# Seven instead of five of the sixteen readouts on GpSimd, another order of rows, and 43 routed tiles

### What is the reference?

```python
def step(h, inputs):                     # the scan, 128 channels x 16 states
    dt_t, B_t, C_t, u_t = inputs
    dA = jnp.exp(dt_t[:, :, None] * A)
    h = dA * h + (dt_t * u_t)[:, :, None] * B_t[:, None, :]
    y = jnp.einsum('bdn,bn->bd', h, C_t)
    return (h, y)
...
logits = xf @ router_w.T                 # the experts of layer 0: 2 of 8 per token
top_vals, top_idx = jax.lax.top_k(logits, TOP_K)
for e in range(N_EXPERTS):
    h = jax.nn.silu(xf @ w_gate[e]) * (xf @ w_up[e])
    out = out + comb[:, e:e + 1] * (h @ w_down[e])
out = out + jax.nn.silu(xf @ sg) * (xf @ su) @ sd
```

### What does the change do?

GpSimd reads out items 0, 2, 5, 6, 9, 10, 13 in place of 1, 4, 7, 10, 13. VectorE keeps the pairs (3,4), (7,8), (11,12), (14,15) and the single item 1; it had five pairs and a single. The rows of `rep` lie as dt, dt·u, dt, dt·u, ..., B, C, B, C, ... in place of four rows of each kind, and so dt and dt·u of a channel are stored to DRAM as one contiguous piece. `last` and `u` get a row pitch of 464 elements (`u` begins two elements in), and `hcp` has four slots in place of five. The routed tiles are 43 in place of 44, with the loops of the expert stage unrolled for an odd count.

```diff
+STEP = TC + 2
-ON_POOL = (1, 4, 7, 10, 13)
+ON_POOL = (0, 2, 5, 6, 9, 10, 13)
-HCP, HCD = 5, 2 * PAIR_SLOTS
+HCP, HCD = 4, 2 * PAIR_SLOTS
+def dt_row(i):
+    return 2 * (i % NG)
+def dtu_row(i):
+    return 2 * (i % NG) + 1
+def b_row(i):
+    return 2 * NG + 2 * (i // NG)
+def c_row(i):
+    return 2 * NG + 2 * (i // NG) + 1
-RTILES = TOPK[0] * B * HW // P + NE
+RTILES = TOPK[0] * B * HW // P + NE - 1
-        u, sz = sb("u", [P, UBUFS, TC]), sb("sz", [P, UBUFS, TC])
+        u, sz = sb("u", [P, UBUFS, STEP])[:, :, STEP - TC:STEP], sb("sz", [P, UBUFS, TC])
-        hcp, last = sb("hcp", [P, HCP, TC]), sb("last", [P, NP_, TC])
+        hcp, last = sb("hcp", [P, HCP, TC]), sb("last", [P, NP_, STEP])
-                    rows = half_rows.rearrange("o (d w q) n -> q (o d) w n", w=2, q=NG)[q]
+                    rows = half_rows.rearrange("o (d q w) n -> q (o d) w n", w=2, q=NG)[q]
...
-                        pool.tensor_tensor(hcp[:, (NP_ * k + n) % HCP, :], last[:, n, :], rep[:, first + 3 * NG + i // NG, :],
+                        pool.tensor_tensor(hcp[:, (NP_ * k + n) % HCP, :], last[:, n, 0:TC], rep[:, first + c_row(i), :],
                                            ALU.mult).then_inc(hcp_ready, 1)
...
-                        pool.tensor_tensor(dbu[:, i % 4, :], rep[:, first + NG + i % NG, :], rep[:, first + 2 * NG + i // NG, :],
+                        pool.tensor_tensor(dbu[:, i % 4, :], rep[:, first + dtu_row(i), :], rep[:, first + b_row(i), :],
                                            ALU.mult).then_inc(dbu_ready, 1)
...
-                        c_rep = rep[:, c_rows + i // NG:c_rows + (end - 1) // NG + 1, :]
+                        c_rep = rep[:, first + c_row(i):first + c_row(end - 1) + 1:2, :]
```

More of the change, by code:

```diff
@@ L91 @@
 CAP_TILES = -(-CAP // P)
-assert RTILES % 2 == 0 and STILES % 2 == 0 and B * HW % P == 0
+assert RTILES % 2 == 1 and STILES % 2 == 0 and B * HW % P == 0
 ROUND = 1.5 * 2.0 ** 23
@@ L662, in _ @@
                             act.wait_ge(hc_ready, START + ND * chunk + ON_DVE.index(LAST_OF[free]) + 1)
-                        nc.scalar.activation(state[:, state_bank(k, i), 0:TC], rep[:, par * REP_ROWS + i % NG, :], ACT.Exp,
+                        nc.scalar.activation(state[:, state_bank(k, i), 0:TC], rep[:, par * REP_ROWS + dt_row(i), :], ACT.Exp,
                                              scale=m["acol"][:, i:i + 1]).then_inc(decay_ready, 1)
@@ L834, in _ @@
                     dve.wait_ge(rep_loaded, 16 * NS * (k + 1))
-                    c_rows = k % 2 * REP_ROWS + 3 * NG
+                    first = k % 2 * REP_ROWS
                     def read_out(i):
@@ L854, in _ @@
                             dve.wait_ge(hcp_ready, START + NP_ * k + n + 1 - NP_)
-                            nc.vector.tensor_tensor_scan(last[:, n, :], bank, dbu[:, i % 4, :],
+                            nc.vector.tensor_tensor_scan(last[:, n, 0:TC], bank, dbu[:, i % 4, :],
                                                          last[:, n, TC - 1:TC], ALU.mult, ALU.add).then_inc(scan_done, 1)
@@ L1296, in phase_moe0 @@
         TILES, LOOSE = STILES + RTILES, 10
-        HALF, LAST = STILES // 2, (STILES + RTILES) // 2 - 1
+        HALF, LAST = STILES // 2, (STILES + RTILES) // 2
         def tile(i, off):
@@ L1337, in _ @@
                 store(tile(HALF - 1, off))
-            with sp.Fori(HALF, LAST) as i:
+            with sp.Fori(HALF, LAST - 1) as i:
                 for off in range(2):
@@ L1341, in _ @@
                         load_weights(tile(i, off + 2), which)
+            for which in range(2):
+                load_weights(tile(LAST, 0), which)
         @block.gpsimd
@@ L1387, in _ @@
             for par in range(2):
-                pool.wait_ge(added[par], 16 * (RTILES // 2))
+                pool.wait_ge(added[par], 16 * ((RTILES + 1 - par) // 2))
         @block.tensor
@@ L1510, in _ @@
             pe.wait_ge(w["down_loaded"], 16 * NE)
-            with pe.Fori(HALF, LAST) as i:
+            with pe.Fori(HALF, LAST - 1) as i:
                 for off in (1, 2):
@@ L1514, in _ @@
                     narrow(tile(i, off - 1))
-            widen_routed(tile(LAST, 1), lambda: None)
+            widen_routed(tile(LAST - 1, 1), lambda: turn_routed(tile(LAST, 0)))
+            narrow(tile(LAST - 1, 0))
+            widen_routed(tile(LAST, 0), lambda: None)
+            narrow(tile(LAST - 1, 1))
             narrow(tile(LAST, 0))
-            narrow(tile(LAST, 1))
         @block.scalar
@@ L1589, in _ @@
             two_tiles(HALF)
-            with act.Fori(HALF + 1, LAST) as i:
+            with act.Fori(HALF + 1, LAST - 1) as i:
                 two_tiles(i)
-            silu(tile(LAST, 1))
-            for off in (0, 1):
-                scale_out(tile(LAST, off))
+            silu(tile(LAST - 1, 1))
+            copy_routed(tile(LAST, 0))
+            scale_out(tile(LAST - 1, 0))
+            silu(tile(LAST, 0))
+            for off in (1, 2):
+                scale_out(tile(LAST - 1, off))
         @block.vector
@@ L1708, in _ @@
                 multiply(tile(0, n))
-            with dve.Fori(LOOSE // 2, TILES // 2) as i:
+            with dve.Fori(LOOSE // 2, LAST) as i:
                 for off in range(2):
                     multiply(tile(i, off))
+            multiply(tile(LAST, 0))
 def weights1(nc, a, g, ctx):
@@ L1826, in layout @@
         out[f"L{l}_xpw"] = c("x_proj_w")
-        bc = c("x_proj_w")[DR:].reshape(2, NM, NS, DI).transpose(2, 0, 1, 3).reshape(2 * DS, DI)
+        bc = c("x_proj_w")[DR:].reshape(2, NM, NS, DI).transpose(2, 1, 0, 3).reshape(2 * DS, DI)
         out[f"L{l}_bcT"] = bc.T
```

### What does the profiler show before the change?

The page is one execution under the profiler, slowest core; times in us unless marked ns, Lnnn a source line. Parts: engine busy times, 40 slices in busy tenths (PEclk is TensorE's granted clock), DMA queues, the critical chain, the costliest instruction groups (busy, mean ns, idle before and its releaser), DMA issues. The chain is left out here.

```text
span 1829.5 us, 24351 instructions
## 1 busy us (share of the span) xinstructions
PE 1535.5 (84%) x6886; PEld 1006.2 (55%) x6887; DVE 1216.9 (67%) x2017; ACT 1004.6 (55%) x1752; POOL 1143.8 (63%) x1124
## 2 busy tenths in 40 slices
PE   5788889888868999999994478988888877689996
PEld 3333333333328998888883133333333335679995
DVE  5799999999997531111112489999999999621102
ACT  4888888888751211222221688888888864123332
POOL 2699999999982001444444389999999995112220
PEclk8899999999998999999997699999999999579997
DMA  4898888888834215777776589888888880855554
GB/s 111 192 215 185 195 190 191 189 186 192 185 77 144 72 53 163 220 210 222 219 212 136 129 192 205 186 191 190 189 193 194 191 187 1 261 192 192 177 177 137
DMA packets 106359, 317.73 MB, mean 174 GB/s; under 512 B 17985, under 2 KB 72657, under 8 KB 95633
## 3 DMA queue, kind: packets, MB, share of 16 engines
q1 hardware_dynamic: 95408, 298.46, 66.3%
q0 software_dynamic: 10848, 18.10, 4.2%
HBM read 266.14 MB, written 48.93 MB: 172 GB/s over the span
## 5 line engine op out<-in xcount | busy, mean ns | idle before, releaser
L740 POOL TENSOR_TENSOR mamba_dbu<-mamba_rep 128x462 f32<-128x462 f32 x640 | 679.4, 1085 | 54.7 <-DMA mamba_rep<-bc_rows 27.9
L858 DVE TENSOR_TENSOR_SCAN mamba_state<-mamba_state,mamba_carry,mamba_dbu 128x462 f32<-128x462 f32 x440 | 502.1, 1176 | 21.5 <-POOL mamba_dbu L740 12.2
L540 PE MATMUL mamba_ysum<-mamba_hc,all_sel 128*128 128x462 f32 x880 | 399.1, 566 | 108.0 <-DVE mamba_hc L844 108.0
L663 ACT ACTIVATE mamba_state<-mamba_rep,all_m_acol 128x462 f32<-128x462 f32 x640 | 391.2, 639 | 178.7 <-DVE mamba_hc L844 123.4
L540 PEld LDWEIGHTS mamba_ysum<-mamba_hc,all_sel 128*128 128x128 f32 x880 | 161.5, 192 | 315.9 <-DVE mamba_hc L844 184.2
L844 DVE TENSOR_TENSOR mamba_hc<-mamba_state,mamba_rep 128x924 f32<-128x924 f32 (+1 forms) x240 | 248.5, 1035 | 0.0
L1615 DVE TENSOR_TENSOR moe_h<-moe_sg,moe_up 128x512 f32<-128x512 f32 x62 | 42.6, 688 | 288.0 <-PE moe_up L1424 281.9
L855 DVE TENSOR_TENSOR_SCAN mamba_last<-mamba_state,mamba_last,mamba_dbu 128x462 f32<-128x462 f32 x200 | 231.4, 1157 | 0.0
L735 POOL TENSOR_TENSOR mamba_hcp<-mamba_last,mamba_rep 128x462 f32<-128x462 f32 x200 | 214.0, 1070 | 4.8 <-DVE mamba_last L855 3.9
L535 PE MATMUL mamba_ysum<-mamba_hcp,all_sel 128*128 128x462 f32 x400 | 188.9, 554 | 0.0
L1385 POOL DMA_INDIRECT token_rows<-moe_eo,moe_row x44 | 69.8, 1586 | 139.6 <-ACT moe_eo L1558 123.0
(11 more groups left out here) (256 smaller groups left out, 2429.7 us busy)
## 6 DMA issues: line engine op xcount, KB each, us to landing
mamba_rep<-bc_rows SPq DMA_DIRECT2D x160, 462.0 KB, 14.0
mamba_rep<-dt_rows SPq DMA_DIRECT2D x160, 462.0 KB, 8.0
weights_wgu<-in_L_gu_dram SPq DMA_DIRECT2D x88, 512.0 KB, 4.6
weights_w<-in_L_w_dram SPq DMA_DIRECT2D x33, 1024.0 KB, 5.2
dt_rows<-mamba_dd SPq DMA_DIRECT2D x160, 115.5 KB, 2.3
mamba_xs<-seq_scratch SPq DMA_DIRECT2D x68, 116.0 KB, 9.7
normed_rows<-xn SPq DMA_DIRECT2D x16, 288.0 KB, 4.5
weights_wd<-in_L_wd_dram SPq DMA_DIRECT2D x8, 512.0 KB, 8.8
```

Source lines behind the costliest of these rows:

```text
L540: nc.tensor.matmul(ysum[:, 0:TC], sel[:, i % NG, :], hc[:, hc_slot(k, n), :], start=False, stop=end).then_inc(hc_summed, 1)
L663: nc.scalar.activation(state[:, state_bank(k, i), 0:TC], rep[:, par * REP_ROWS + i % NG, :], ACT.Exp, scale=m["acol"][:, i:i + 1]).then_in ...
L740: pool.tensor_tensor(dbu[:, i % 4, :], rep[:, first + NG + i % NG, :], rep[:, first + 2 * NG + i // NG, :], ALU.mult).then_inc(dbu_ready, 1)
L858: nc.vector.tensor_tensor_scan(bank, bank, dbu[:, i % 4, :], carry[:, i:i + 1], ALU.mult, ALU.add).then_inc(scan_done, 1)
```

### How fast was the old version?

| what | before |
|---|---|
| median of 3 runs | 1834.77 us (1829.56 to 1836.73) |
| profiled execution | 1831.31 us, its span 1829.5 us |
| scan loop of layer 1, 1045 to 1530 us: VectorE busy | 470.49 of 485 us |
| the same: GpSimd, TensorE, ScalarE busy | 453.96, 408.49, 382.29 us |
| the same: mean busy share of the DMA engines | 0.85 |
| the same: GpSimd's wait for DMA of B and C | 14.1 us in 13 waits |
| the same: VectorE's wait for `dbu` | 11.1 us in 3 waits, one of them 10.6 |
| experts of layer 0, 570 to 980 us: TensorE busy | 378.82 of 410 us |

### What was predicted before the run?

VectorE was taken to bound the scan chunk at 23.98 us, with GpSimd nearly as full. From 1834.8 us, 14 us for 40 shorter chunks and 5 us for one routed tile come off: 1816 us, range 1798 to 1832.

### What happened to the run time?

New time over old: 0.992, so faster.

The changed kernel takes 1817.94 us (median of 4 runs, 1815.98 to 1818.57) against 1833.14 us for the kernel before in the same comparison: a ratio of 0.992, 95% interval 0.9897 to 0.9943. That is 15 us less, with an interval of about 10 to 19 us. The profiled execution took 1818.06 us, its span is 1816.3 us, 13.2 us under the span of before.

The account below looks back on a forecast made before the run.

Parts of the forecast that it names:

- GpSimd has room for two more readouts if all its multiplies run at the fast pace: GpSimd in the scan chunk: in the new row order 24 multiplies, all at 0.96 us start to start, take 23.0 us.
- the strongest way to slower: GpSimd's pace ignores row distance, two further readouts cost 1.04 us each, chunk 25.0 us, kernel 1870 us; slower overall 0.06.
- The wait at item 10: Scan chunk: items 9 and 10 share a PSUM bank, Ln and two table loads between their decays; VectorE idles 0.7 us.
- 23.6 us a chunk, 0.35 less, or 14 us over 40 chunks: Scan loops: the chunk goes from 23.98 us to 23.6 us, given as 0.35 less, saving 14 us over 40 chunks.
- the 1.1 of the prediction: VectorE in the scan chunk: one paired readout with its carry copy taken off, about 1.1 us a chunk, leaving 22.9 us.
- The tile, 5.3 us: Expert stage: one routed tile less saves 5.3 us, from (42.6 + 288.0) / 62.
- The chain of prep, store of dt and loads: Scan chunk: prep, dt store, dt load, B and C load as tight as VectorE; GpSimd waited 1.88 and 1.98 us.

### Why was the prediction right, and which terms were off?

**The main cause.** VectorE set the scan chunk before, with 23.93 us of work and no idle time. The change takes one of its paired readouts away, which leaves 22.82 us of work, as the last chunk but one of each loop shows, where nothing is waited for. It gives back 0.87 us of the 1.11 as a wait for ScalarE (0.77 us of idle time, and some 0.09 us of overlap with the instruction ahead). With ScalarE's Ln replaced by a copy the first chunk of each loop took 22.83 us in place of 23.69. The steady chunk so falls by only 0.24 us, to 23.69, and the two scan loops by 3.84 and 3.54 us. With 5.2 us between the loops, where one expert tile fewer is computed, and 0.6 us elsewhere this makes the 13.2 us by which the traced span is shorter; the times fell by 15 us. With the old list of readouts alone put back the kernel took 1823.48 us, 5.5 us more, with 23.92 us a chunk.

**GpSimd has room for two more readouts if all its multiplies run at the fast pace: right.** The prediction read two paces, 0.96 and 1.12 us, and tied them to whether the two operands lie an odd or an even number of rows apart. The changed kernel shows 0.96 to 0.98 throughout. When one operand of the products was moved by one row and nothing else was touched, every product took 1.12 us and the kernel 1886 us (one run). With the whole old layout put back under the new list it took 1866 us, as the strongest way to slower (1870 us) had it for the case that the fast pace does not come.

**The wait at item 10: right, but small.** The prediction estimated 0.7 us of VectorE idle from the order of ScalarE's work; the trace has 0.77 us in chunk after chunk, and it lengthens the chunk by 0.87. The cause has two parts: items 9 and 10 share a PSUM bank, so ScalarE can't compute the decay of item 10 before the scan of item 9 is through, and Ln with its two table loads of 1.28 us stands between the two decays. The second part is shown, since the wait went when Ln was replaced by a copy; the first is read from the program. With the old list of readouts, where the two items have different banks, the wait is gone too, but that list changes more, and no run gave item 10 alone another bank.

**"23.6 us a chunk, 0.35 less, or 14 us over 40 chunks": this is the term that was mis-sized; it measured 7.4 us.** The 0.35 is itself a slip: 23.98 less 23.6 is 0.38. The pace of before was read from GpSimd's starts over two chunks, and GpSimd waited for its loads 0.10 us longer at the end of that stretch (1.98 us) than at its start (1.88); VectorE's own starts in it give 23.93 and not 23.98. VectorE's paired readout was worth 1.11 us, as the 1.1 of the prediction had it, but the wait cost 0.87 and not 0.7. That leaves 0.24 us a chunk, or 9.6 us over 40. Most of the other 2.2 us is in a few chunks near the start of each loop that became longer (25.07 and 25.49 us against 24.52 and 24.25 before), where GpSimd waits up to 3.3 us for B and C; with half of these loads left out they took 23.69 us like the others.

**The tile, 5.3 us: right that it counts, more likely 3.4.** The traces of before and after have 5.2 us between them from loop to loop, but six traces with 43 tiles spread over 4 us there and their mean is 3.4 us under that of the two with 44; with 44 tiles put back the time went up by 3.3 us.

**The chain of prep, store of dt and loads "as tight as VectorE": half right.** It does not set the steady chunk, since with half of the loads left out it stayed at 23.69 us. But it lies close beneath: when Ln and its table loads were taken away, VectorE's wait for ScalarE went, the 17 chunks between the first and the last two of a loop took 23.6 to 23.7 us in the mean, and 8.3 us were gained where 22 to 28 would have come if ScalarE alone stood in the way. In its place GpSimd waited for B and C (20.7 us in both loops, 13.7 in the changed kernel) and VectorE for GpSimd, whose 24 multiplies alone make 23.04 us a chunk.

That the total came out at 1817.94 us for 1816 is in part luck. The loops gained 7.4 us for 14 and the tile some 3.4 for 5.3, about 11 us together; the times fell by 15, with an interval of 10 to 19. The other 4 us are not explained by any run here and are of the size by which the kernel before varies from run to run (1829.56 to 1836.73).

### What carries over to other kernels?

Before work is moved to a second engine, look at each instruction's pace from start to start on that engine, not at the mean of the group: two paces within one group point to something in the operands that can be changed, and here that made room for two more instructions. When the fullest engine is relieved, count what stands just under it: here a bank shared by two neighbours met a fixed 3.67 us of ScalarE and gave back over three quarters of the gain (0.87 of 1.11 us a chunk), and a full GpSimd with its loads lay close behind. An experiment that removes the new wait tells how much is to be had there (8.3 us here, not the 31 that 0.87 us in each of 36 chunks add up to). And what a stretch costs is best read from start to start and over several executions: the idle time in brackets was 0.1 us short of the wait's cost, and a single pair of traces made the tile look half as dear again as all of them do.

### What did the runs show of the hardware?

GpSimd's float32 multiply of two SBUF operands of 128x462 takes 0.96 us from start to start when the operands lie an odd number of 1848-byte rows apart, and 1.12 us when the number is even; moving one operand by one row moved all 16 products of a chunk from one pace to the other. For the other multiplies the pace was seen to change only together with the whole layout. The Trainium skill (GPSIMD Engine Reference, Instruction dispatch) says that the two operands share one read port and puts the floor at about 2.5 cycles an element, which at its clock of 1.2 GHz is an estimate of 0.96 us for 462 elements; the fast pace of the trace agrees, and the page has no word of the operands' distance. Why the distance matters was not settled by these runs.

Storing dt and dt·u as one piece per channel made the four DMAs of a chunk cheaper to issue: 1.69 us in the changed kernel against 2.51 and 3.16 us in two chunks of before, and 2.51 us again with the old rows put back.

A table load took 1.28 us in these traces, twice around each Ln. The Trainium skill (ScalarE: Activation LUTs, What ACT_TABLE_LOAD costs) gives the same figure for the load itself and adds a drain, for about 2.66 us at every switch. The trace agrees on the load but shows no such drain: from the end of the decays at 1251.54 to the start of Ln at 1252.85 it takes 1.31 us in all. The Trainium skill (ScalarE: Activation LUTs, Table sets: the hidden batching unit) also names a set that holds both exp and ln, with which no load would be needed between them; that was not tried here.
